# Attention steps written as 64-row matmul halves that swap PSUM banks, and exponentials with or without a bias operand

## The chip, the cores and the metric

The kernel runs on all 8 cores of one Trainium2 chip. The batch of 16 sequences is split, two sequences to a core, and the cores do not talk to each other. The metric is the device time of one execution in microseconds (us), which is that of the slowest core. TensorE has a granted clock that the profile lists as a share of full speed: 1.00 is the 2.4 GHz level and 0.50 the 1.2 GHz level.

## The reference, cut to what matters

```python
x = x + _layernorm(_L0_attn_ref(_layernorm(x), wq, bq, wk, bk, wv, bv, wo, bo))
x = x + _layernorm(_L0_ffn_ref(_layernorm(x), w1, conv_w, conv_b, w2))
...
# attention: x is (16, 2048, 1024), 16 heads of 64
q = jnp.einsum('bsd,hde->bhse', x, wq) + bq      # k and v alike
scores = jax.nn.softmax(jnp.einsum('bhse,bhte->bhst', q, k) / sqrt(64), axis=-1)
att = jnp.einsum('bhst,bhte->bhse', scores, v)
...
# feed-forward: 1024 -> 4096 -> 1024
h = silu(conv3(bit_linear(x, w1)))               # int8 activations, ternary weights
y = bit_linear(h, w2)
```

The ternary form of a weight matrix is its values divided by the mean of their magnitudes, rounded and cut to -1, 0 and 1; so all of a matrix must be read once for the mean before a value can be rounded.

## The kernel before

A core works through its two sequences, each in three parts: an attention part, an output projection with layernorm, and the feed-forward part. The function `_attention` writes the first of them, and only that one is touched. It is called once for each of the two sequences (`s` is 0 or 1) and gives each engine a function with its own program: `sync` (SP, which starts DMAs), `gpsimd` (POOL), `tensor` (TensorE), `vector` (VectorE, DVE in the rows) and `scalar` (ScalarE, ACT in the rows). The order on each engine is the order in which its function is written. Between the engines there are only semaphores, on which an instruction waits for a count; no scheduler moves anything.

The 16 heads are taken as 8 pairs. A pair of heads is 128 rows of a matmul: the first head in rows 0 to 63, the second in rows 64 to 127. A pair has 64 steps (`t` runs over 8 x 64 of them, `u` is the step in the pair), one for each of 4 blocks of 512 queries and, inside a block, 16 tiles of 128 keys. A block is thus 16 steps. In one step TensorE does this:

- `scores(t + 2)` (line 408): two matmuls with 64 rows each, one for each head, into the two halves of a score buffer of 1024 columns in PSUM. There are two such buffers (`scp`), so the scores two steps ahead wait until ScalarE has read the exponentials of step `t` (`ex`).
- `project(...)` (line 365): one of the 128 matmuls with 128 rows that make q and k of the next pair, eight of which add up to one output of 512 columns in one of two PSUM banks (`bank`).
- `attv(t)` (line 423): two matmuls with 128 rows, one for each head, which add the exponentials times the values into the accumulator `acc` (psa in the rows). One extra column of ones among the values gives the sums that softmax divides by. The first of a block waits until VectorE has copied the accumulator of the block before (`taken`).

Once in 8 steps `sum_squares` (line 373) adds up the squares of the q or k just made. ScalarE takes the exponential of one step's 1024 columns at a time (line 660), with a bias operand `small(p, 13)`, and writes it to one of four tiles (`exps`). The bias is a shift for the whole pair that keeps the exponentials from overflowing:

```python
v.tensor_scalar(small(p, 12), small(p, 11), -1.02, 80.0, ALU.mult, ALU.add)
v.tensor_scalar_min(small(p, 13), small(p, 12), 0.0)
```

Here `small(p, 11)` is the root of the product of the largest sum of squares of q and that of k, which `shift_a` multiplies, `bound_root` on GpSimd takes the root of, and `shift_b` turns into the shift. VectorE has these tasks in the step loop of `vector`: `take` at the end of a block (line 569, two copies of the accumulator), `qk_evac` for each output of the projection (lines 517 or 520, then the squares, line 525), `largest` (line 531, the maximum of a row of squares), `invert` and `scale` (lines 494 and 501, the division by the sums, which SyncE has moved through memory since `take`).

In the first sequence alone VectorE also makes the feed-forward weights ternary, twice in a block: `magnitude` (line 575) in the first half of the 512 steps, which reads a tile of 2048 columns and sums its magnitudes, and `to_ternary` (lines 594 and after, two passes over such a tile) in the second half. GpSimd loads the tiles (`load_w`) and stores the ternary ones (`store_f8`). The loop of TensorE stands thus:

```python
for t in range(T):
    p, u = t // 64, t % 64
    if t + 2 < T:
        scores(t + 2)
    if u < 56:
        if p + 1 < NPAIR:
            project(p + 1, u + 8)
...
    attv(t)
```

## Time and profile before

| what | us |
|---|---|
| three runs, device time | 2726.6, 2774.9 (the median), 2859.85 |
| the profiled execution, device time | 2721.9 |
| its span on the slowest core, first to last instruction | 2720.4 |
| spans of the eight cores | 2706.7 to 2720.4 |
| TensorE busy | 2426.4 (89% of the span) |
| ScalarE busy | 1808.1 (66%) |
| VectorE busy | 1835.2 (67%) |
| GpSimd busy | 605.7 (22%) |

The profile is of one execution on its slowest core. The mean granted clock of TensorE in it is 0.960. The busy times are averages over stages of different kinds, so they don't tell by themselves which engine paces which stage; the rows by stage, further down, do. A busy TensorE counts the time from the start of its matmuls to their modelled ends, and its records in a row show the start and the length of a group of them.

### The profile page before, as it was taken

What the parts mean: (1) busy time and instruction counts of PE and PEld (TensorE: products, weight loads), DVE (VectorE), ACT (ScalarE), POOL (GpSimd) and SP (SyncE); (2) the same over time, 40 slices, a digit from 0 to 9 for tenths busy, and PEclk for the clock granted to TensorE, in tenths of its full rate; (3) what the DMA queues carried; (4) which work ended last, traced back from release to release, by engine and by line L of the source; (5) the groups of instructions that cost most, each with busy time, mean ns of one, the idle gap of its engine ahead of it and who ended that gap; (6) DMA issues with size and microseconds to landing.
All of it is one profiled execution on the core that took longest, in us unless ns stands there. A gap on an engine that the chain in (4) does not pass through costs nothing. (4 is left out here: it accounts for less than half of the span.)

```text
span 2720.4 us, 38498 instructions; the slowest of 8 cores (2706.7 to 2720.4 us)
## 1 busy us (share of the span) xinstructions
PE 2426.4 (89%) x11618; PEld 935.2 (34%) x11618; DVE 1835.2 (67%) x2605; ACT 1808.1 (66%) x1812; POOL 605.7 (22%) x553
## 2 busy tenths in 40 slices
PE   4989999999876979999889999999998787999986
PEld 2422222222233434444343222222222343444432
DVE  4667777777686868778755455455546867787773
ACT  2288988888845855555123999999995666556431
POOL 1100001333354012333540000000002600223345
PEclk9999999999997989999999999999999888999998
DMA  7643333454544211221545000000012431111112
GB/s 157 129 123 121 124 121 132 135 154 143 186 139 146 89 39 47 86 78 55 124 145 88 17 13 17 17 13 17 17 47 77 140 131 48 55 62 70 63 62 77
DMA packets 76581, 238.32 MB, mean 88 GB/s; under 512 B 8032, under 2 KB 16352, under 8 KB 76128
## 3 DMA queue, kind: packets, MB, share of 16 engines
q0 software_dynamic: 41696, 126.36, 15.8%
q1 hardware_dynamic: 34688, 109.51, 12.2%
q8 instruction: 102, 1.67, 0.2%
q14 instruction: 95, 0.78, 0.1%
HBM read 210.94 MB, written 42.21 MB: 93 GB/s over the span
## 5 line engine op out<-in xcount | busy, mean ns | idle before, releaser
L660 ACT ACTIVATE s_pt<-psc,s_bnd 128x1024 bf16<-128x1024 f32 x1024 | 1096.9, 1119 | 134.9 <-PE psc L408 111.4
L423 PE MATMUL psa<-s_pt,s_vsb 128*65 128x512 bf16 (+1 forms) x2048 | 628.6, 384 | 38.1 <-DVE s_ivfm L569 33.6
L1071 PE MATMUL psc<-s_w2q,s_gact 128*128 128x512 fp8e4 x2048 | 459.6, 384 | 20.4 <-POOL s_gact L1327 11.2
L408 PE MATMUL psc<-s_qk 64*128 64x512 bf16 x2048 | 403.8, 390 | 26.5 <-ACT s_pt L660 20.3
L1282 ACT ACTIVATE s_gact<-s_hb,cb_sb,cw_sb 128x512 bf16<-128x512 bf16 x256 | 187.5, 803 | 304.8 <-DVE s_hb L1134 304.7
L365 PE MATMUL psb<-s_xn,s_xqfm 128*128 128x512 bf16 x1024 | 380.5, 393 | 3.8 <-DVE s_bnd L531 3.7
L1327 POOL CAST s_gact<-s_yi 128x1024 bf16<-128x1024 int16 x128 | 181.1, 1442 | 679.1 <-DVE s_yi L1198 679.0
L1071 PEld LDWEIGHTS psc<-s_w2q,s_gact 128*128 128x128 bf16 x2048 | 202.2, 99 | 269.6 <-issue 36.2
L423 PEld LDWEIGHTS psa<-s_pt,s_vsb 128*65 128x65 bf16 (+1 forms) x2048 | 211.7, 110 | 202.4 <-issue 104.1
L1036 PE MATMUL psa<-s_xqfm,s_w1g 128*128 128x512 bf16 x1024 | 245.9, 393 | 19.7 <-DVE s_sgb L1190 10.8
L408 PEld LDWEIGHTS psc<-s_qk 64*128 64x128 bf16 x2048 | 101.7, 93 | 461.5 <-issue 461.5
L494 DVE RECIPROCAL s_ivfm<-s_ivfm 128x512 f32<-128x512 f32 x64 | 214.2, 3347 | 47.9 <-DMA s_ivfm<-sums 47.7
L1036 PE MATMUL psb<-s_xqfm,s_w1g 128*128 128x512 bf16 x1024 | 234.0, 379 | 0.0
L520 DVE TENSOR_SCALAR s_qk<-psb,bk_sb 128x512 bf16<-128x512 f32 x64 | 48.0, 750 | 189.3 <-PE psb L365 189.3
L365 PEld LDWEIGHTS psb<-s_xn,s_xqfm 128*128 128x128 bf16 x1024 | 98.7, 97 | 222.8 <-issue 208.8
L1198 DVE TENSOR_TENSOR s_yi<-s_gact,s_sgb 128x1024 int16<-128x1024 bf16 x128 | 163.3, 1317 | 13.5 <-POOL s_gact L1327 12.2
L1290 ACT ACTIVATE s_s<-s_hb,cw_sb 128x512 bf16<-128x512 bf16 x256 | 162.8, 706 | 0.0
L531 DVE TENSOR_REDUCE s_bnd<-psb 128x1 f32<-128x512 f32 x128 | 87.9, 690 | 95.1 <-PE psb L373 93.4
L1036 PEld LDWEIGHTS psa<-s_xqfm,s_w1g 128*128 128x128 fp8e4 x1024 | 100.1, 100 | 141.1 <-issue 36.3
L341 POOL TENSOR_TENSOR s_bnd<-s_bnd,phalf_sb 128x1 f32<-128x1 f32 x16 | 8.8, 551 | 617.5 <-DVE s_bnd L540 617.5
L1122 DVE TENSOR_TENSOR s_hb<-psb,s_ivfm 128x1024 bf16<-128x1024 f32 x64 | 78.3, 1223 | 87.3 <-PE psb L1036 71.6
L1036 PEld LDWEIGHTS psb<-s_xqfm,s_w1g 128*128 128x128 fp8e4 x1024 | 97.7, 98 | 113.4
(120 smaller groups left out, 2741.0 us busy)
## 6 DMA issues: line engine op xcount, KB each, us to landing
s_wst<-w_t POOLq DMA_DIRECT2D x64, 1024.0 KB, 6.3
s_w1g<-w1q SPq DMA_DIRECT2D x64, 512.0 KB, 3.2
s_wst<-x SPq DMA_DIRECT2D x32, 512.0 KB, 4.2
s_ivfm<-sums SPq DMA_DIRECT2D x128, 128.0 KB, 3.0
s_xb<-x SPq DMA_DIRECT2D x32, 512.0 KB, 4.2
x2scr<-s_xb SPq DMA_DIRECT2D x32, 512.0 KB, 2.7
s_x2b<-x2scr POOLq DMA_DIRECT2D x16, 1024.0 KB, 5.2
out<-s_x2b POOLq DMA_DIRECT2D x32, 512.0 KB, 3.8
```

The costliest lines, as they stand in the source:

```text
L365: ins = t_.matmul(bank(n), wt[:, c0:c0 + 128], xn1[:, dc * S + nb * 512:dc * S + (nb + 1) * 512], start=(dc == 0), stop=(dc == DC - 1))
L408: ins = t_.matmul(scp[t % 2][:, h * 512:(h + 1) * 512], kbuf(p)[r, kt * 128:kt * 128 + 128], qbuf(p)[r, qb * 512:qb * 512 + 512], start=Tr ...
L423: t_.matmul(acc[0:rows, h * 512:(h + 1) * 512], vsb[:, v0:v1], exps(t)[:, h * 512:(h + 1) * 512], start=(kt == 0), stop=(kt == NT - 1)).th ...
L494: v.reciprocal(ivr[:, 1024:1536], ivr[:, 1024:1536]).then_inc(nrm)
L531: v.reduce_max(small(n // 8, n % 2 * 4 + n % 8 // 2), bank(n), AX.X).then_inc(sq_max)
L660: a.activation(exps(t), scp[t % 2][:], AF.Exp, bias=small(p, 13)).then_inc(ex)
L1036: ins = t.matmul(hps[h][:, (c - 2 * h) * 512:(c - 2 * h + 1) * 512], w1g[:, w0:w0 + 128], xqfm[:, x0:x0 + 512], start=(dc == 0), stop=(dc ...
L1071: ins = t.matmul(fps[:, f0:f0 + 512], gact[:, g0:g0 + 128], w2q[:, c * D + nb * 512:c * D + (nb + 1) * 512], start=(c == 0), stop=(c == HC ...
L1198: v.tensor_tensor(rounded(u), gview(W, u), bass.AP(sgb, pr * 256, [[512, 128], [0, 4], [1, 256]]), ALU.mult).then_inc(quant)
L1282: a.activation(gchunk(P, c), hrow(P, c, 1), AF.Identity, bias=sb["cb"][:, cc:cc + 1], scale=sb["cw"][:, 3 * cc + 1:3 * cc + 2])
L1290: ins = a.activation(s2[:, o:o + 512], hrow(P, c, 2), AF.Identity, scale=sb["cw"][:, 3 * cc + 2:3 * cc + 3])
L1327: g.tensor_copy(gview(W, u), rounded(u)).then_inc(cst)
```

## The change

All four kinds of matmul in the step loop become rounds. A round is two matmuls of 64 rows each, one for the upper and one for the lower 64 rows of the same operands, which write to two different PSUM banks. What was one matmul of 128 rows into one bank becomes one half in a round and the other half, with the banks swapped, in the next round: `project_round` does a q half and a k half at once, `attv_round` a half for the first head and one for the second, `squares_round` likewise. Each round that adds to a bank waits for the round that wrote it last, on new semaphores (`swap`, `opened`) or on `av`. Since q and k are now made together, the projection has 16 rounds for each block of 16 steps. The list `ROUNDS` says how many of them stand in which step: they are put into steps 8 to 15 and 0 and 1, and none into steps 2 to 7. The squares follow in step 6, and at the start of a block the attention rounds of step 0 are put off to step 1. The last step of a block without projection, in the last pair, keeps two whole matmuls (`attv_whole`).

VectorE's tasks are moved to match: both evacuations stand at step 2, both maxima at step 6, the weights of the first sequence at steps 7 and 13 (before: 6 and 14), and `shift_a` and `shift_b` some steps earlier. `take` waits for the whole block instead of for each head. GpSimd takes the root of the bound at an earlier place among its weight loads. ScalarE reads the shift of a pair into a register and branches on it: where its bits are zero, the 64 exponentials of the pair have no bias operand, otherwise they are as before.

```diff
+    swap, opened = sem("banks_left"), sem("block_opened")
+
+    ROUNDS = [(0, 1), (1, 2), (3, 1), (4, 2), (6, 1), (7, 2), (9, 2), (11, 1), (12, 2), (14, 2)] + [(0, 0)] * 6
...
-            if j % 8 == 7 and j < 63:
+            if j % 8 == 6 and j < 62:
                 bound_root(j // 8 + 1)
...
+        def project_round(d, r):
...
+            p, nb, dc = d // 4, d % 4, r // 2
+            if r == 0:
+                t_.wait_ge(sq_max, 2 * d)
+                if s == 0 and 2 * d == TOTAL_N + 2:
+                    t_.wait_ge(w_sum, 34)
+            elif d > 4 or r > 12:
+                t_.wait_ge(swap, 16 * (d - 4) + r - 12)
+            for half in range(2):
+                rows = slice(64 * half, 64 * half + 64)
+                proj = (r + half) % 2
+                c0 = proj * DC * D + dc * D + p * 128
+                ins = t_.matmul(bank(proj), wt[rows, c0:c0 + 128],
+                                xn1[rows, dc * S + nb * 512:dc * S + (nb + 1) * 512],
+                                start=(r == 0), stop=(r == 15))
+            if r < 15:
+                ins.then_inc(swap)
+            else:
+                ins.then_inc(qk_done, 2)
+
-        def attv(t):
-
+        def attv_round(t, r):
+
+
+            p, kt = t // 64, t % 16
+            if r == 0:
+                t_.wait_ge(ex, t + 1)
+                if kt == 0 and t >= 16:
+                    t_.wait_ge(taken, 2 * (t // 16))
+            swapped = (kt + (kt < 3) + r) % 2
+            v0 = (kt * NPAIR + p) * 129
+            for half in range(2):
+                rows = slice(64 * half, 64 * half + 64)
+                h = half ^ swapped
+                out, v1, v2 = (128, v0 + 1, v0 + 129) if h else (65, v0, v0 + 65)
+                ins = t_.matmul(acc[0:out, h * 512:(h + 1) * 512], vsb[rows, v1:v2],
+                                exps(t)[rows, h * 512:(h + 1) * 512],
+                                start=(kt == 0 and r == 0), stop=(kt == NT - 1 and r == 1))
+            if r == 1:
+                ins.then_inc(av)
+            elif kt == 0:
+                ins.then_inc(opened)
...
         for t in range(T):
-            p, u = t // 64, t % 64
+            k, d = t % 16, (t + 8) // 16 + 4
+            r0, n = ROUNDS[(k + 8) % 16]
...
+            squares = k == 6 and t // 16 + 4 < 4 * NPAIR
+            if n and k == 0:
+                project_round(d, r0)
             if t + 2 < T:
                 scores(t + 2)
...
+            if n == 2 and k:
+                project_round(d, r0)
+            if squares:
+                squares_round(t // 16 + 4, 0)
+            if k == 1:
+                attv_round(t - 1, 0)
+            elif k == 2:
+                t_.wait_ge(opened, t // 16 + 1)
+                attv_round(t - 1, 0)
+            elif k == 3:
+                t_.wait_ge(av, t - 2)
+                attv_round(t - 1, 0)
+                attv_round(t, 0)
+            elif k and (k < 15 or n):
+                t_.wait_ge(av, t - 2 if k == 4 else t - 1)
+                attv_round(t, 0)
+            if n == 1 and k < 15:
+                project_round(d, r0)
+            if k == 4:
+                attv_round(t - 2, 1)
+            if k == 15 and not n:
+                t_.wait_ge(av, t - 1)
+            if k >= 2:
+                attv_round(t - 2 if k in (2, 3) else t - 1, 1)
+            if n == 2:
+                project_round(d, r0 + 1)
+            elif n and k == 15:
+                project_round(d, r0)
+            if k == 15 and n:
+                t_.wait_ge(av, t)
+                attv_round(t, 1)
+            elif k == 15:
+                attv_whole(t)
+            if squares:
+                squares_round(t // 16 + 4, 1)
...
-                v.wait_ge(av, 2 * (16 * b + 15) + h + 1)
+                v.wait_ge(av, 16 * b + 16)
...
-            if u % 8 == 0 and p + 1 < NPAIR:
-                qk_evac(8 * (p + 1) + u // 8)
-            if u % 8 == 4 and p + 1 < NPAIR:
-                largest(8 * (p + 1) + u // 8)
-                if u == 60:
+            if t % 16 == 2 and p + 1 < NPAIR:
+                qk_evac(8 * (p + 1) + u // 16 * 2)
+                qk_evac(8 * (p + 1) + u // 16 * 2 + 1)
+            if t % 16 == 6 and p + 1 < NPAIR:
+                largest(8 * (p + 1) + u // 16 * 2)
+                largest(8 * (p + 1) + u // 16 * 2 + 1)
+                if u == 54:
                     shift_a(p + 1)
+            if u == 58 and p + 1 < NPAIR:
+                shift_b(p + 1)
...
-                if t % 8 == 6 and t < T // 2:
-                    magnitude(t // 8)
-                elif t % 8 == 6:
-                    to_ternary(t // 8 - 32)
+                if t % 16 in (7, 13):
+                    w = t // 16 * 2 + (t % 16 == 13)
+                    if t < T // 2:
+                        magnitude(w)
+                    else:
+                        to_ternary(w - 32)
...
+        def exponentials(p, shifted):
+            for t in range(64 * p, 64 * p + 64):
+                if t >= 4:
+                    a.wait_ge(av, t - 3)
+                a.wait_ge(sc, t + 1)
+                if shifted:
+                    a.activation(exps(t), scp[t % 2][:], AF.Exp, bias=small(p, 13)).then_inc(ex)
+                else:
+                    a.activation(exps(t), scp[t % 2][:], AF.Exp).then_inc(ex)
+
+        for p in range(NPAIR):
+            a.wait_ge(shift, 5 * p + 5)
+            bits = a.value_load(small(p, 13)[0:1, :].bitcast(I32))
+            with a.If(bits == 0):
+                exponentials(p, False)
+            with a.Else():
+                exponentials(p, True)
```

On TensorE, in the step loop of the first sequence, two steps stand like this before. psc is a score buffer, psb the banks of projection and squares, psa the accumulator; s_qk holds q and k, s_pt the exponentials, s_vsb the values, s_xn_84 the normed input and s_xqfm the projection weights, which share their memory with a later tensor.

```order
L408 MATMUL psc<-s_qk 128x512 [waits s0p3_exp_done]
L408 MATMUL psc<-s_qk 128x512
L365 MATMUL psb<-s_xn_84,s_xqfm 128x512
L423 MATMUL psa<-s_pt,s_vsb 65x512 [waits s0p3_exp_done]
L423 MATMUL psa<-s_pt,s_vsb 128x512
L408 MATMUL psc<-s_qk 128x512 [waits s0p3_exp_done]
L408 MATMUL psc<-s_qk 128x512
L365 MATMUL psb<-s_xn_84,s_xqfm 128x512 [waits s0p3_squares_max]
L423 MATMUL psa<-s_pt,s_vsb 65x512 [waits s0p3_exp_done]
L423 MATMUL psa<-s_pt,s_vsb 128x512
```

One step of the changed program, the tenth of a block, stands like this.

```order
L448 MATMUL psc<-s_qk 128x512 [waits s0p3_exp_done]
L448 MATMUL psc<-s_qk 128x512
L387 MATMUL psb<-s_xn_84,s_xqfm 128x512 [waits s0p3_banks_left]
L387 MATMUL psb<-s_xn_84,s_xqfm 128x512
L467 MATMUL psa<-s_pt,s_vsb 128x512 [waits s0p3_attv_done,s0p3_exp_done]
L467 MATMUL psa<-s_pt,s_vsb 65x512
L467 MATMUL psa<-s_pt,s_vsb 128x512
L467 MATMUL psa<-s_pt,s_vsb 65x512
L387 MATMUL psb<-s_xn_84,s_xqfm 128x512 [waits s0p3_banks_left]
L387 MATMUL psb<-s_xn_84,s_xqfm 128x512
```

Each row is now a half of 64 rows. The step has five rounds, two of them of projection, and its first attention round waits for the last round of the step before, while other steps of the block have three rounds and no projection.

On VectorE, one block of the first sequence, from copy to copy, stands like this before, while the weights are averaged. s_ivfm holds the copies of the accumulator, s_sq the squares, s_bnd the maxima, s_wst a tile of the feed-forward weights.

```order
L569 COPY s_ivfm<-psa 128x512
L517 TENSOR_SCALAR s_qk<-psb,bq_sb 128x512
L525 TENSOR_TENSOR s_sq<-s_qk 128x512
L531 TENSOR_REDUCE s_bnd<-psb 128x1
L575 TENSOR_REDUCE s_wsum<-s_wst 128x1
L520 TENSOR_SCALAR s_qk<-psb,bk_sb 128x512
L525 TENSOR_TENSOR s_sq<-s_qk 128x512
L494 RECIPROCAL s_ivfm<-s_ivfm 128x512
L501 TENSOR_TENSOR s_attn<-s_ivfm 64x512 x2
L531 TENSOR_REDUCE s_bnd<-psb 128x1
L575 TENSOR_REDUCE s_wsum<-s_wst 128x1
L569 COPY s_ivfm<-psa 65x512
```

The same block of the changed program stands like this.

```order
L665 COPY s_ivfm<-psa 128x512
L613 TENSOR_SCALAR s_qk<-psb,bq_sb 128x512
L621 TENSOR_TENSOR s_sq<-s_qk 128x512
L616 TENSOR_SCALAR s_qk<-psb,bk_sb 128x512
L621 TENSOR_TENSOR s_sq<-s_qk 128x512
L627 TENSOR_REDUCE s_bnd<-psb 128x1 x2
L671 TENSOR_REDUCE s_wsum<-s_wst 128x1
L590 RECIPROCAL s_ivfm<-s_ivfm 128x512
L597 TENSOR_TENSOR s_attn<-s_ivfm 64x512 x2
L671 TENSOR_REDUCE s_wsum<-s_wst 128x1
L665 COPY s_ivfm<-psa 65x512
```

The first maximum and the second evacuation have changed places, so that both maxima stand in one row ahead of the weights, the inverse, the weights again and the copies.

On ScalarE, a pair of the changed program stands like this, where the program before has 64 rows of line 660 with the bias in s_bnd and no branch.

```order
L766 TENSOR_LOAD s_bnd [waits s0p3_shift_step]
L767 COMPARE_AND_BRANCH
L762 ACTIVATE s_pt<-psc 128x1024 [waits s0p3_attv_done,s0p3_scores_done] x64
L767 UNCONDITIONAL_BRANCH
L760 ACTIVATE s_pt<-psc,s_bnd 128x1024 [waits s0p3_attv_done,s0p3_scores_done] x64
L769 UNCONDITIONAL_BRANCH
```

The wait for the shift has moved from the first exponential of a pair to the read ahead of the branch, which stands behind the last exponential of the pair before.

## Rows read from the trace of the kernel before

**Rows 1.** Windows by stage: us, busy time of each engine, granted clock, DMA.

```profile
126.00:745.00 619.00, 572.14 (x2540) 168.17 (x2540) 442.62 (x457) 548.68 (x512) 127.54 (x131) 0.98 0.43 140
...
1481.00:2063.00 582.00, 561.26 (x2537) 166.72 (x2538) 291.44 (x356) 546.83 (x513) 3.83 (x7) 0.99 0.06 19
```

**Rows 2.** Timeline of TensorE, one step of the second sequence (start us, us).

```profile
1488.39 0.39 PE L408 MATMUL psc<-s_qk 64*128 64x512 bf16 x2
1488.71 0.39 PE L365 MATMUL psb<-s_xn,s_xqfm 128*128 128x512 bf16 x1
1488.94 0.59 PE L423 MATMUL psa<-s_pt,s_vsb 128*65 128x512 bf16 x2
1489.47 0.39 PE L408 MATMUL psc<-s_qk 64*128 64x512 bf16 x2
```

**Rows 3.** Timeline where scores(0), scores(1) stand back to back.

```profile
125.23 0.60 PE L408 MATMUL psc<-s_qk 64*128 64x512 bf16 x4
```

**Rows 4.** Timeline of ScalarE in the last pair, which has no projection.

```profile
2017.88 16.19 ACT L660 ACTIVATE s_pt<-psc,s_bnd 128x1024 bf16<-128x1024 f32 x16 [0.20 <-PE psc L408]
2034.27 16.19 ACT L660 ACTIVATE s_pt<-psc,s_bnd 128x1024 bf16<-128x1024 f32 x16 [0.20 <-PE psc L408]
```

**Rows 5.** Timeline at a block's end, second sequence: who waits for whom.

```profile
1555.81 0.59 PE L423 MATMUL psa<-s_pt,s_vsb 128*65 128x512 bf16 x2
1556.10 4.13 ACT L660 ACTIVATE s_pt<-psc,s_bnd 128x1024 bf16<-128x1024 f32 x4 [1.38 <-DVE s_bnd L547]
1556.30 1.29 DVE L569 COPY s_ivfm<-psa 65x512 f32<-65x512 f32 x2 [0.40 <-PE psa L423]
...
1557.36 0.39 PE L408 MATMUL psc<-s_qk 64*128 64x512 bf16 x2 [0.95 <-ACT s_pt L660]
```

**Rows 6.** Timeline of ScalarE at the next pair's start.

```profile
1629.67 10.61 ACT L660 ACTIVATE s_pt<-psc,s_bnd 128x1024 bf16<-128x1024 f32 x10 [1.46 <-DVE s_bnd L547]
```

**Rows 7.** Source line 569 in two stretches of the first sequence.

```profile
L569 DVE COPY s_ivfm<-psa x25: 676/677/687, 209.8 to 439.4; 65x512 f32<-65x512 f32 x13, 128x512 f32<-128x512 f32 x12
...
L569 DVE COPY s_ivfm<-psa x26: 675/678/687, 439.4 to 676.8; 65x512 f32<-65x512 f32 x13, 128x512 f32<-128x512 f32 x13
```

**Rows 8.** Timeline of ScalarE: activations without a pointer operand.

```profile
867.88 1.93 ACT L857 ACTIVATE s_xqfm<-psb 128x1024 bf16<-128x1024 bf16 x2
871.37 1.02 ACT L857 ACTIVATE s_xqfm<-psb 128x1024 bf16<-128x1024 bf16 x1 [1.56 <-PE psb L781]
```

**Rows 9.** Timeline of ScalarE where the table of functions is loaded.

```profile
1479.83 1.28 ACT L660 ACT_TABLE_LOAD   x1 [29.37 <-PE psc L408]
...
1481.12 3.12 ACT L660 ACTIVATE s_pt<-psc,s_bnd 128x1024 bf16<-128x1024 f32 x3
```

**Rows 10.** Timeline of VectorE over one block of the first sequence.

```profile
509.69 3.35 DVE L494 RECIPROCAL s_ivfm<-s_ivfm 128x512 f32<-128x512 f32 x1
513.14 1.40 DVE L501 TENSOR_TENSOR s_attn<-s_ivfm 64x512 bf16<-64x512 f32 x2
514.57 0.69 DVE L531 TENSOR_REDUCE s_bnd<-psb 128x1 f32<-128x512 f32 x1
...
517.10 1.29 DVE L594 TENSOR_SCALAR s_wst<-s_wst,swcol_sb 128x2048 f32<-128x2048 f32 x1
...
519.70 1.28 DVE L569 COPY s_ivfm<-psa 65x512 f32<-65x512 f32 x2
```

**Rows 11.** Groups by line: busy us, mean ns | idle us before, releaser.

```profile
L575 DVE TENSOR_REDUCE s_wsum<-s_wst 128x1 f32<-128x2048 f32 x32 | 73.0, 2280 | 5.4 <-DMA s_wst<-w_t 5.1
```

**Rows 12.** Windows of 1.0 to 3.4 us around two waits of TensorE.

```profile
459.20:461.10 1.90, 0.00 (x0) 0.03 (x1) 1.90 (x3) 0.82 (x1) 0.60 (x1) 1.00 0.00 0
...
462.80:466.20 3.40, 3.40 (x11) 0.68 (x10) 1.17 (x3) 1.93 (x2) 1.30 (x2) 0.50 0.35 106
...
1556.40:1557.40 1.00, 0.05 (x3) 0.07 (x2) 1.00 (x2) 1.00 (x2) 0.00 (x0) 1.00 0.00 0
```

**Rows 13.** The page's DMA issues: engine, count, KB each, us to landing.

```profile
x2scr<-s_xb SPq DMA_DIRECT2D x32, 512.0 KB, 2.7
```

More of the change, by code:

```diff
@@ L369, in project, with squares_round @@
                 ins.then_inc(qk_done)
+        def project_round(d, r):
[17 more added lines that the diff above has]
+                ins.then_inc(qk_done, 2)
+        def squares_round(d, r):
+            if r == 0:
+                t_.wait_ge(qk_out, 4 * d + 4)
+            else:
+                t_.wait_ge(swap, 16 * (d - 4) + 4)
+            for half in range(2):
+                rows = slice(64 * half, 64 * half + 64)
+                proj = (r + half) % 2
+                ins = t_.matmul(bank(proj), one16[rows, :], square(proj)[rows, :],
+                                start=(r == 0), stop=(r == 1))
+            if r == 0:
+                ins.then_inc(swap)
+            else:
+                ins.then_inc(sq_sum, 2)
         def sum_squares(n):
@@ L411, in scores, with attv_whole @@
             ins.then_inc(sc)
-        def attv(t):
+        def attv_round(t, r):
+            p, kt = t // 64, t % 16
+            if r == 0:
+                t_.wait_ge(ex, t + 1)
[3 more added lines that the diff above has]
+            v0 = (kt * NPAIR + p) * 129
+            for half in range(2):
+                rows = slice(64 * half, 64 * half + 64)
+                h = half ^ swapped
[7 more added lines that the diff above has]
+                ins.then_inc(opened)
+        def attv_whole(t):
             p, kt = t // 64, t % 16
             t_.wait_ge(ex, t + 1)
+            v0 = (kt * NPAIR + p) * 129
             for h in range(2):
-                if kt == 0 and t >= 16:
-                    t_.wait_ge(taken, 2 * (t // 16 - 1) + h + 1)
-                v0 = (kt * NPAIR + p) * 129
-                rows, v0, v1 = (128, v0 + 1, v0 + 129) if h else (65, v0, v0 + 65)
-                t_.matmul(acc[0:rows, h * 512:(h + 1) * 512], vsb[:, v0:v1],
-                          exps(t)[:, h * 512:(h + 1) * 512],
-                          start=(kt == 0), stop=(kt == NT - 1)).then_inc(av)
+                out, v1, v2 = (128, v0 + 1, v0 + 129) if h else (65, v0, v0 + 65)
+                ins = t_.matmul(acc[0:out, h * 512:(h + 1) * 512], vsb[:, v1:v2],
+                                exps(t)[:, h * 512:(h + 1) * 512], start=False, stop=True)
+            ins.then_inc(av)
         def transpose(i):
@@ L453, in tensor @@
                 sum_squares((i - 7) // 2 + 1)
-        for m in range(8):
-            project(1, m)
+        t_.wait_ge(sq_max, 8)
+        for dc in range(6):
+            for proj in range(2):
+                c0 = proj * DC * D + dc * D + 128
+                t_.matmul(bank(proj), wt[:, c0:c0 + 128], xn1[:, dc * S:dc * S + 512],
+                          start=(dc == 0), stop=False)
         scores(0)
@@ L511, in qk_evac @@
             p, proj, nb = n // 8, n % 2, n % 8 // 2
-            v.wait_ge(qk_done, n + 1)
+            v.wait_ge(qk_done, n + 1 if p == 0 else n // 2 * 2 + 2)
             if p >= 2 and n % 8 == 0:
@@ L527, in largest @@
         def largest(n):
-            v.wait_ge(sq_sum, n + 1)
+            v.wait_ge(sq_sum, n + 1 if n < 8 else n // 2 * 2 + 2)
             if n >= 16:
@@ L630, in vector @@
                 scale(v, t // 16 - 1)
-            if u == 62 and p + 1 < NPAIR:
-                shift_b(p + 1)
             if s == 0 and t < T:
@@ L652, in scalar @@
         normed(a, EARLY, NT)
-        for t in range(T):
-            p = t // 64
-            if t % 64 == 0:
-                a.wait_ge(shift, 5 * p + 5)
-            if t >= 4:
-                a.wait_ge(av, 2 * (t - 4) + 2)
-            a.wait_ge(sc, t + 1)
-            a.activation(exps(t), scp[t % 2][:], AF.Exp, bias=small(p, 13)).then_inc(ex)
+        def exponentials(p, shifted):
[5 more added lines that the diff above has]
+                    a.activation(exps(t), scp[t % 2][:], AF.Exp, bias=small(p, 13)).then_inc(ex)
+                else:
+                    a.activation(exps(t), scp[t % 2][:], AF.Exp).then_inc(ex)
[6 more added lines that the diff above has]
+                exponentials(p, True)
     parts.early, parts.early_loads, parts.powers = EARLY, early_loads, powers
```

21 lines of the change are left out of this document (7 added, 14 removed).

## Prediction

> **What bounds the kernel now.** I read the windows by stage first [rows 1]. Two attention stages hold 1201 of the 2720 us of the span: the first sequence's (619 us), in which the feed-forward weights are also made ternary, and the second's (582 us), without that work. The change touches nothing else. In both, TensorE is busy over 90% and ScalarE 89 to 94%, so the next question is which paces a step. The timeline of one step answers it [rows 2]: from one pair of score matmuls to the next is 1.08 us, and every gap in it is TensorE's own: scores to projection 0.32, projection to the first attention-value matmul 0.23, that one to the second 0.21 and from there to the next scores 0.32. A matmul of 512 columns takes 0.21 to 0.23 behind one of its kind, and two pairs of 64-row halves back to back also take 0.21 a pair (0.60 less 0.39) [rows 3]. So it is not the half matmuls that are slow: each step pays about 0.1 us where it goes from 64 rows to 128, and 0.1 where it goes back. ScalarE could go faster: with no projection in its way a block of 16 exponentials takes 16.19, so one starts 1.0 after the other [rows 4]. TensorE is the bound of a normal step, with ScalarE 7% behind it.
>
> A pair of the second sequence (4 blocks of 16 steps) takes 73.57, from 1556.10 to 1629.67 [rows 5, 6], so a block is 18.4. In the first sequence, the copies of line 569 that open a block give 19.1 (229.6 over 12 blocks) while weights are averaged and 19.7 (236.8 over 12) while they are made ternary [rows 7]. There, VectorE's own work is what stretches a block.
>
> **What is removed: the change of mode.** All four kinds of matmul become pairs of 64-row halves. The work stays the same: 16 scores rounds, 32 of attention times values, 16 of projection and 2 of squares a block, 66 rounds of 0.217 = 14.3 us. The old block had the same 66 and about 32 changes of 0.1. If nothing else waited, 3.2 us a block would go.
>
> **What is removed: the bias.** An activation of the same size without any pointer operand lasts 1.02, and two of them 1.93, so one starts 0.91 after another [rows 8]; with the bias it was 1.0 [rows 4]. I take 0.91 for the new exponentials, 14.6 a block. The shift is the smaller of zero and 80 less 1.02 times the bound; worked out from the reference's inputs the bound is near 47 in the two pairs tried, so the branch without bias is taken. [...]
>
> **What is added: waits of TensorE on itself.** Since halves swap banks, a round must wait until the round that last wrote its bank is done. The nearest rows: the last attention matmuls start at 1555.81 and the copy waiting for the first of them starts at 1556.30, 0.49 later; an exponential ends 1.11 after 1556.10 and the scores that wait for it start at 1557.36, 0.15 later [rows 5]. Taking 0.09 of the 0.49 as VectorE's own start, a guess, a round can follow the one it waits for after about 0.40 + 0.15 = 0.55. In the order of the new program dependent rounds mostly stand three apart (0.65), which hides it; five a block stand two apart (0.43) where TensorE is late, at 0.1 each. One of the five falls inside a longer wait: 0.4 us. Bounds: 0 if the wait is shorter than 0.43, and 66 x 0.1 if no distance hides it.
>
> **What is added: three longer waits a block.** (1) The first attention round of a block waits until both copies of line 569 are done: 0.49 + 1.29 + 0.15 = 1.93 after the last one of the old block [rows 5], and five rounds and a self-wait (1.3) now stand between; with the start of the block's second step it leaves 0.4. (2) That lateness reaches ScalarE: there are four exponential tiles, so the fifth exponential of a block waits for the first tile's second round, which now comes a step later. Followed through steps 2 to 6, TensorE waits 0.5, 0.1 and 0.5 for exponentials, 1.1. (3) Projection restarts at step 8, after both maxima of the squares that step 6 ended: 0.49 + 1.3 + 0.15 = 1.94 after the last squares round, and TensorE is there after 1.4: 0.5. All in all 14.3 + 0.4 + 0.4 + 1.1 + 0.5 = 16.7, against ScalarE's 14.6. For the second sequence I take 16.8.
>
> **What is added: the switch at a pair.** Between pairs ScalarE now reads the shift, branches, and, as the compiled program shows, loads its table of functions at the head of each branch. A load is 1.28 and the activation follows at once (1479.83 + 1.28 = 1481.11) [rows 9]. The read and the branches are in no row. Below, zero: they run under the last exponential (0.91). [...] I take 1.0 seen, since only the excess over 0.91 shows. So 2.3; TensorE is late by 0.7 at that point anyway and then waits 1.5 for (1) and (2), which hides 1.5: 0.8 is left. The old wait for the shift at this place (1.38 and 1.46) [rows 5, 6] goes, as the shift is made 4 steps earlier; it is inside the 73.57. [...]
>
> **Second sequence.** A pair is 4 x 16.8 + 0.8 = 68.0, a gain of 5.6, seven times 39. In the last pair a block is 16.4 now [rows 4] and about 15.0 then (14.6 and 0.4); with an unhidden switch of 2.3 it gains 3. Together 42.
>
> **First sequence: VectorE closes a loop.** The new order puts both maxima at step 6, then weights, inverse and scaling, weights, and the copies, all in a row. Durations [rows 10]: maxima 1.3, weights 2.60 (517.10 to 519.70), inverse 3.45, scaling 1.43, weights 2.60, copies 1.28, together 12.7; while weights are averaged (2.28 less the overlap, 2.2 each) [rows 11] 11.9. After the copies TensorE needs 5.5 from the block's first attention round to the last squares round (20 rounds and the 1.1 of wait 2), and the two handovers cost 0.49 and 0.15. The loop is 18.8, or 18.0. TensorE's own way from the squares to the next block is 45 rounds and about 1.2 of waits, 11.0, so it stands 2.3 or 1.5 in each loop. The first 16 blocks gain 19.1 - 18.0 = 1.1 each, 18. In the next 12 the wait has a price: after 1.9 us with no matmul the granted clock fell to 0.50, the 1.2 GHz level, for 3.4 us [rows 12], while at the waits of 0.95 in the second sequence it stayed at 1.00. Half rate there lengthens the loop by 1.5, since eight rounds take twice as long and ScalarE waits for them: 20.3, 0.6 worse than 19.7, so -7. GpSimd's root of the bound moves one weight load forward in its queue, which hides: that load is for a use a block later. The pair's small operations now in the chain, 0.9 six times, take 5, the last pair gives 4. For the clock falling in a third of the first 16 blocks, whose 1.5 of wait lies between the two rows, I take off 8. That leaves 2.
>
> **Sum.** 42 + 2, less 3 for two table loads ahead of the output projection: 41 us. The profiled execution took 2721.9 (span 2720.4 and 1.5 around it), so **2681 us**, -1.5%. That execution is the fast end: the lowest of the three runs is 2726.6 and their median 2774.9, and I forecast the fast end. Over 2% either way is about what this kernel's measurement tells from no change: 2667 and 2776.
>
> **Rivals.** (A) The loop of the first sequence doesn't bind and the waits hide: blocks of 15.3 in the second sequence (ScalarE's 14.6 and a little) and 17.5 in the first give 28 x 3.1 + 28 x 1.9 - 14 = 126, 2596; this and the way to the forecast's edge is its stretch, 2596 to 2655. For it: VectorE idles 290 of 582 us in the second sequence [rows 1]. Against: the chain in the first is one of durations, not of waits. (B) The loop binds harder: the clock falls in most blocks of both sequences, 1.5 more in 28 + 14 blocks: 2744. For: new short waits in each block; against: at 0.95 it didn't fall. (C) Slower: the switch. [...] It turns the result at 1.0 + 41/14 = 3.9 us a switch. [...] (D) The halves don't run side by side when they accumulate: rounds cost 0.43, and it is slower than (C). Against: the score halves already run so [rows 3], and the new rounds differ only in adding to their bank.
>
> **How the numbers follow.** Forecast 0.50, between 2655 and 2705 (the self-waits from none to 1 us a block, the switch from 0 to 2); A 0.25; B 0.13; C 0.09; D 0.03. The range of 8 in 10 goes from 2615, which leaves out less than half of A, to 2745, where B ends. Faster by over 2%: A's 0.25 and 0.15 of the forecast's lower edge, 0.40; slower: C and D beyond 2776, 0.09; within: 0.51.
>
> **What would show it.** Score rounds followed 0.22 later by others; exponentials of 1.02, 0.91 apart in the last pair; blocks of 16.8 in the second sequence and 18 to 20 in the first, with TensorE waiting for line 665 (the old 569) there; ScalarE idle by 1 to 3 us at each pair. I am wrong if the first sequence's blocks fall near 16.5, if switches show over 4 us, or if rounds are 0.4 apart at full clock.

## Result and the profile after

The changed kernel took 2703.7 to 2704.4 us; the ratio to the kernel before is 0.9912, with a 95% interval of 0.9883 to 0.9941. So it is faster by 0.9%, which is clear of the noise and less than the 2% that the prediction set for a faster kernel. From profiled execution to profiled execution it gained 18 us (2721.9 to 2703.7) of the 41 forecast: inside the range, with less than half of the gain. All times here and below are of runs in which no die ran at a lower granted clock than the other, and where that happened in a profiled execution (e2 and e10) stretches are taken from the undisturbed cores 4 to 7. Where the gain went, as medians over the cores of times between exponentials in the two profiles:

| stretch | before | after | forecast of the difference |
|---|---|---|---|
| to the first exponential | 125.8 | 130.8 | 0 |
| first sequence's exponentials | 614.2 | 614.0 | -2 |
| between the sequences | 737.4 | 740.3 | +3 for both ends |
| second sequence's exponentials | 581.4 | 552.4 | -42 |
| to the end | 654.8 | 655.6 | (in the +3) |

The stretches add up to a gain of 20.5, not 18, since each is the median of eight cores and the time is that of the slowest.

The windows of both attention stages, which answer to [rows 1] (us, then busy time of TensorE, its weight loads, VectorE, ScalarE and GpSimd, the granted clock, DMA share, GB/s):

```profile
132.00:751.00 619.00, 527.93 (x4036) 223.60 (x4038) 439.26 (x457) 504.57 (x520) 133.24 (x131) 0.95 0.43 140
1490.00:2046.00 556.00, 509.62 (x4036) 219.09 (x4036) 288.30 (x358) 504.80 (x520) 3.83 (x7) 0.99 0.06 20
```

TensorE fell from 572 to 528 busy us in the first and from 561 to 510 in the second: the changes of mode are gone from both. In the first the span gained nothing from it, and the clock fell from 0.98 to 0.95. The timeline of TensorE in a step with two projection rounds (start us, us) answers to [rows 2]:

```profile
1874.81 0.41 PE L448 MATMUL psc<-s_qk 64*128 64x512 bf16 x2
1875.04 0.39 PE L467 MATMUL psa<-s_pt,s_vsb 64*65 64x512 bf16 x2
1875.26 0.39 PE L387 MATMUL psb<-s_xn,s_xqfm 64*128 64x512 bf16 x2
1875.47 0.39 PE L467 MATMUL psa<-s_pt,s_vsb 64*65 64x512 bf16 x2
1875.69 0.40 PE L448 MATMUL psc<-s_qk 64*128 64x512 bf16 x2
```

Every round follows the last after 0.21 to 0.23, whatever its kind. The waits of the new order in the second sequence (TensorE's timeline, where it waits), which answer to [rows 5]:

```profile
1870.44 0.39 PE L448 MATMUL psc<-s_qk 64*128 64x512 bf16 x2 [0.22 <-ACT s_pt L762]
...
1873.30 0.39 PE L387 MATMUL psb<-s_xn,s_xqfm 64*128 64x512 bf16 x2 [0.30 <-DVE s_bnd L627]
...
1882.85 0.41 PE L467 MATMUL psa<-s_pt,s_vsb 64*128 64x512 bf16 x2 [0.24 <-DVE s_ivfm L665]
...
1887.60 0.39 PE L448 MATMUL psc<-s_qk 64*128 64x512 bf16 x2 [0.22 <-ACT s_pt L762]
```

They are of the three forecast kinds, and from 1870.44 to 1887.60 the block takes 17.16. A smaller kind of wait has no releaser in the rows. Here two rounds start 0.33 after the one before instead of 0.21 to 0.23:

```profile
1881.14 0.39 PE L387 MATMUL psb<-s_xn,s_xqfm 64*128 64x512 bf16 x2
1881.35 0.39 PE L448 MATMUL psc<-s_qk 64*128 64x512 bf16 x2
1881.68 0.39 PE L387 MATMUL psb<-s_xn,s_xqfm 64*128 64x512 bf16 x2
1881.89 0.39 PE L448 MATMUL psc<-s_qk 64*128 64x512 bf16 x2
1882.22 0.39 PE L387 MATMUL psb<-s_xn,s_xqfm 64*128 64x512 bf16 x2
```

Both are projection rounds with one other round between them and the projection round before, and they follow that one by 0.54. Now ScalarE's timeline at three pair changes, which answers to [rows 6, 9]:

```profile
273.24 4.99 ACT L762 ACTIVATE s_pt<-psc 128x1024 bf16<-128x1024 f32 x5 [0.27 <-PE psc L448]
282.30 1.28 ACT L762 ACT_TABLE_LOAD   x1 [4.08 <-issue]
283.60 3.82 ACT L762 ACTIVATE s_pt<-psc 128x1024 bf16<-128x1024 f32 x4
...
1556.27 3.07 ACT L762 ACTIVATE s_pt<-psc 128x1024 bf16<-128x1024 f32 x3
1561.44 1.28 ACT L762 ACT_TABLE_LOAD   x1 [2.10 <-PE psa L467]
...
1770.39 4.98 ACT L762 ACTIVATE s_pt<-psc 128x1024 bf16<-128x1024 f32 x5 [0.28 <-PE psc L448]
1775.39 1.28 ACT L762 ACT_TABLE_LOAD   x1
1776.68 3.77 ACT L762 ACTIVATE s_pt<-psc 128x1024 bf16<-128x1024 f32 x4
```

At 1775.39 the load follows the last exponential at once, and from the start of the last exponential of the pair to that of the next is 2.33 us. At 282.30 ScalarE stands 4.08 for "issue", that is for nothing the profile shows (the shift that it reads there was ready at 275.4, on VectorE's timeline); at 1561.44 the wait is put down to TensorE, but the record behind the jump itself comes 2.6 after the jump's, where it takes 0.4 at 1775.39. Below, a record that comes so much later is called late. On every core 9 of the 14 pair changes are of the long kind (3.9 to 7.3 us from exponential to exponential), always the same nine: six in the first sequence, and the first three in the second. The short five take 2.33 to 2.6, about what the kernel before took there (2.5 to 2.6 mostly, waiting for the shift).

What ScalarE waits for at a long change can be read from its own program's DMA queue, q14, which the page lists as kind "instruction" (119 packets, 0.97 MB, so 8 KB each). From e1 to e4 and e10, which differ in ScalarE's program alone, its count goes from 95 to 97 and 127, while that of the other such queue, q8, stays at 132. Here is all that the DMA queues moved from the jump at 1558.38 to the late record at 1560.91, and then, at a short change, from the jump at 1774.35 to 1775.08, when the read behind it was done:

```profile
DMA packets 1, 0.01 MB, mean 3 GB/s; under 512 B 0, under 2 KB 0, under 8 KB 0
q14 instruction: 1, 0.01, 1.4%
...
DMA packets 0, 0.00 MB, mean 0 GB/s; under 512 B 0, under 2 KB 0, under 8 KB 0
```

It is the same at all changes of all cores: in each of the 72 long ones exactly one packet of q14 starts between the jump and the read behind it, 0.6 to 4.0 after the jump, and the read follows that start after 1.4 to 2.3; in the 40 short ones there is none, and the packet before had started 0.7 us or more ahead of the jump.

VectorE's timeline in a block of the first half, from maxima to copies, and TensorE's wait for them, which answer to [rows 10]:

```profile
234.67 1.29 DVE L627 TENSOR_REDUCE s_bnd<-psb 128x1 f32<-128x512 f32 x2 [2.85 <-PE psb L404]
...
245.15 1.27 DVE L665 COPY s_ivfm<-psa 65x512 f32<-65x512 f32 x2
```

```profile
228.49 0.41 PE L467 MATMUL psa<-s_pt,s_vsb 64*128 64x512 bf16 x2 [1.16 <-DVE s_ivfm L665]
...
246.57 0.41 PE L467 MATMUL psa<-s_pt,s_vsb 64*128 64x512 bf16 x2 [1.15 <-DVE s_ivfm L665]
```

From wait to wait is 18.08. The loop is there, with a wait of 1.15. VectorE also stands 2.85 ahead of the maxima. The opening of the first sequence on core 0 (TensorE's timeline, then ScalarE's):

```profile
122.74 0.41 PE L413 MATMUL psb<-s_sq,s_one 128*128 128x512 bf16 x1 [0.88 <-DVE s_sq L621]
124.09 5.28 PE L517 MATMUL psb<-s_xn,s_xqfm 128*128 128x512 bf16 x12 [0.94 <-DVE s_bnd L627]
129.31 0.82 PE L448 MATMUL psc<-s_qk 64*128 64x512 bf16 x4
...
129.99 1.28 ACT L762 ACT_TABLE_LOAD   x1 [32.29 <-PE psc L448]
131.29 1.94 ACT L762 ACTIVATE s_pt<-psc 128x1024 bf16<-128x1024 f32 x2
```

Twelve whole projection matmuls stand ahead of the first scores where there were eight (scores at 127.24 on this core before), they wait for all maxima of the first pair, and they run at half the rate (0.43 apart instead of 0.21 to 0.23; the granted clock from 124.09 to 129.30 is 0.50, and that of the eight before was 0.57). Then the load at the head of the first pair's branch stands between the scores and the first exponential. The kernel before has no load there: its first exponential starts 0.5 to 0.7 after the first scores, that of the changed kernel 1.8 to 2.0.

### The profile page after: what moved, and what is told of

The parts are those of the page before. It is cut to its first block and busy times, and to the rows that moved or that the text cites. A ratio compares the mean times of both kernels' runs of the same rounds, so it can differ in the third digit from the quotient of the medians.

```text
span 2702.1 us, 46235 instructions; the slowest of 8 cores (2685.6 to 2702.1 us)
## 1 busy us (share of the span) xinstructions
PE 2327.6 (86%) x14630; PEld 1042.9 (39%) x14630; DVE 1830.7 (68%) x2605; ACT 1724.3 (64%) x1829; POOL 611.3 (23%) x553
## 5 line engine op out<-in xcount | busy, mean ns | idle before, releaser
L762 ACT ACTIVATE s_pt<-psc 128x1024 bf16<-128x1024 f32 x1024 | 991.1, 1030 | 139.0 <-PE psa L467 83.6
L467 PE MATMUL psa<-s_pt,s_vsb 64*128 64x512 bf16 (+1 forms) x4056 | 670.4, 387 | 47.4 <-DVE s_ivfm L665 40.6
L448 PE MATMUL psc<-s_qk 64*128 64x512 bf16 x2048 | 418.2, 389 | 75.1 <-ACT s_pt L762 67.7
L387 PE MATMUL psb<-s_xn,s_xqfm 64*128 64x512 bf16 x1744 | 353.8, 384 | 15.6 <-DVE s_bnd L627 15.5
L467 PEld LDWEIGHTS psa<-s_pt,s_vsb 64*128 64x128 bf16 (+1 forms) x4056 | 199.6, 101 | 289.0 <-issue 246.6
L448 PEld LDWEIGHTS psc<-s_qk 64*128 64x128 bf16 x2048 | 126.1, 94 | 280.5 <-issue 253.0
L387 PEld LDWEIGHTS psb<-s_xn,s_xqfm 64*128 64x128 bf16 x1744 | 109.0, 93 | 154.1 <-issue 142.1
L665 DVE COPY s_ivfm<-psa 65x512 f32<-65x512 f32 (+1 forms) x128 | 82.0, 680 | 112.0 <-PE psa L467 92.1
L345 POOL TENSOR_TENSOR s_bnd<-s_bnd,phalf_sb 128x1 f32<-128x1 f32 x16 | 14.4, 902 | 593.1 <-DVE s_bnd L636 593.1
```

The source lines that it names most:

```text
L387: ins = t_.matmul(bank(proj), wt[rows, c0:c0 + 128], xn1[rows, dc * S + nb * 512:dc * S + (nb + 1) * 512], start=(r == 0), stop=(r == 15))
L448: ins = t_.matmul(scp[t % 2][:, h * 512:(h + 1) * 512], kbuf(p)[r, kt * 128:kt * 128 + 128], qbuf(p)[r, qb * 512:qb * 512 + 512], start=Tr ...
L467: ins = t_.matmul(acc[0:out, h * 512:(h + 1) * 512], vsb[rows, v1:v2], exps(t)[rows, h * 512:(h + 1) * 512], start=(kt == 0 and r == 0), s ...
L762: a.activation(exps(t), scp[t % 2][:], AF.Exp).then_inc(ex)
```

## Experiments

Ratios are to the kernel before. Stretches are medians over the cores of the profiled execution, in us, from first to last exponential.

| run | device time, us | ratio (95%) | first sequence | second |
|---|---|---|---|---|
| changed kernel | 2703.7 to 2704.4 | 0.991 (0.988 to 0.994) | 614.0 | 552.4 |
| e1 | 2686.2, 2687.3 | none | 607.6 | 542.6 |
| e2 | 2700.2 to 2701.9 | 0.989 (0.987 to 0.991) | 614.9 | 552.2 |
| e3 | 2720.6 to 2741.0 | 0.999 (0.997 to 1.002) | 615.9 | 576.4 |
| e4 | 2692.3 to 2693.3 | 0.986 (0.983 to 0.988) | 609.5 | 545.6 |
| e10 | 2723.1 (one) | none | 620.8 | 563.0 |
| e5 | 2696.3 to 2699.1 | 0.989 (0.985 to 0.993) | 613.9 | 551.9 |
| e6 | 2664.8 to 2678.2 | 0.979 (0.975 to 0.982) | 586.7 | 552.5 |
| e8 | 2656.6 to 2665.1 | 0.976 (0.972 to 0.979) | 583.2 | 552.0 |
| e9 | 2658.6 to 2664.3 | 0.976 (0.972 to 0.980) | 571.2 | 555.5 |
| e11 | 2657.7 to 2662.7 | 0.973 (0.970 to 0.977) | 573.5 | 549.6 |

**e1, no branch and no bias.**

```diff
-            bits = a.value_load(small(p, 13)[0:1, :].bitcast(I32))
-            with a.If(bits == 0):
-                exponentials(p, False)
-            with a.Else():
-                exponentials(p, True)
+            exponentials(p, False)
```

> The changed kernel with ScalarE's read of the shift and its branch taken out: all exponentials are without bias, whatever the shift (the shift is left out of the computation; it is zero for these inputs). Theory 1 (the jump): in the trace of the changed kernel the last exponential of a pair and the first of the next start 2.33 us apart at 5 of 14 pair changes and 3.95 to 7.0 apart at the other 9, where the next record behind the jump comes 2.1 to 5.2 us late; blocks without a pair change are at their own bound. Then all 14 go to about 1.0 to 1.4; the second sequence falls from 553 to about 535 and the first from 614 to about 585: 2655 to 2665. Theory 2 (hidden): those waits lie mostly beside the copies and the fifth exponential's wait, and VectorE's loop binds all the same: 2690 to 2700.

Pair changes fell to 0.9 to 1.3 us as theory 1 has it, but only 17 us came of it, between the two. In the second sequence 9.8 came back (18 expected), in the first half of the first 12.7; in its second half pairs got no shorter (240.8 to 242.6 for three, and 67.2 to 72.8 for the last), so that the first sequence gained 6.4 in all (29 expected).

**e2, the halves alone** (as e1, with `exponentials(p, True)`).

> The changed kernel with the bias in every exponential and no read and no branch: the halves alone. Theory 1 (the exponentials' 0.09 us doesn't bound a block, the jump does): within 12 us of the run without branch and bias, almost all of it in the two last pairs, which have no projection: 2665 to 2675. Theory 2 (the bias matters: ScalarE's 16 starts of 1.0 and its 2.3 of gaps in a block add up to 18.3): blocks of the second sequence of 18 or more, 2690 to 2710.

Blocks with projection stay near where theory 1 puts them: a pair of the second sequence takes 69.5 instead of 68.6, 0.2 a block. The last pair loses 3.6 (62.1 to 65.7). So of the second sequence's 9.6 a good half, 6, lies in the pairs with projection, not almost nothing. With the first sequence that makes 14, a little over the bound of 12. The halves alone give 0.9887, which can't be told from the whole change's 0.9912: the branch gave back all that the bias's removal is worth.

**e3, the old order without bias** (the argument `bias` left out at line 660).

> The kernel before with no bias in any exponential and no branch (the shift is left out; it is zero for these inputs): the other part alone. Theory 1 (TensorE bounds a step of 1.08 us): blocks of the second sequence stay at 18.3 and only the last pair's fall from 16.4 to about 15: 2715 to 2725 in its profiled execution, at most 10 below the kernel before. Theory 2 (ScalarE binds a part of each step): blocks fall by 0.5 or more, 2690 to 2705.

Theory 1 as to the blocks: the second sequence gains 5.0, of which 4.4 in the last pair, and a pair with projection 0.1. The whole can't be told from no change, and the profiled execution, at 2728.8, missed the 2715 to 2725.

**e4, a short jump, and e10, a longer one.**

```diff
-        def exponentials(p, shifted):
-            for t in range(64 * p, 64 * p + 64):
+        def exponentials(p, shifted, n=64):
+            for t in range(64 * p, 64 * p + n):
...
-                exponentials(p, True)
+                exponentials(p, True, 4)      # e10: 128
```

> The changed kernel, but the branch with bias, which is not taken, has 4 exponentials instead of 64, so that the jump over it is short (the case of a shift below zero is left out). Read, branches and loads of the table stay. Theory 1 (the long jump makes the engine fetch its program): every pair change is like the 5 short ones now, 2.3 us; the second sequence falls from 553 to about 543, the first by 15 to 25: 2670 to 2685. Theory 2 (the read, the branch or the load of the table is what is slow): the 9 long pair changes stay at 4 us and more, 2700 to 2706.

> The changed kernel, but the branch with bias, which is not taken, has 128 exponentials instead of 64, so that the jump over it is twice as long (in the case of a shift below zero too many exponentials are left to run). If the length of the jump is what makes the next record late, all 14 pair changes are late now, by 2 us and more, the 5 that took 2.33 too, the second sequence goes from 552 to about 557 or more, and ScalarE's queue of instructions moves about 24 packets more than the 119 of the changed kernel. If the program's place, not the length, decides, again about 9 of 14 are late and the second sequence stays near 552.

With 4 exponentials jumped over, all 14 changes on all cores take 2.33 to 2.41, with the same read, branches and loads. With 128, all 14 are long (4.1 to 10.2) and the second sequence is 10.6 longer. ScalarE's timeline of e4 at the change at which the changed kernel stood 4.08, and of e10 at one that was short there (the changed kernel's load follows at 203.54 an exponential that ends at 203.49):

```profile
273.19 4.98 ACT L762 ACTIVATE s_pt<-psc 128x1024 bf16<-128x1024 f32 x5 [0.27 <-PE psc L448]
278.19 1.28 ACT L762 ACT_TABLE_LOAD   x1
```

```profile
199.47 5.00 ACT L762 ACTIVATE s_pt<-psc 128x1024 bf16<-128x1024 f32 x5 [0.20 <-PE psc L448]
208.47 1.28 ACT L762 ACT_TABLE_LOAD   x1 [4.00 <-issue]
```

So it is the length of the jump that decides whether changes are late, and the wait is for the program: in e4 no packet of q14 starts between a jump and the read behind it at any of 112 changes, in e10 one or two do at every one. At 64 exponentials the length does not say which changes are late; there it is whether the packet had come before the jump. The nine are the same in e5 and e6, which leave ScalarE's program alone. No run moved the program without changing its length. The expected count of packets was off: q14 moved 95 without a branch (e1), 97 in e4, 119 in the changed kernel, but 127 in e10, not 143. Of the 0.19 MB more in the changed kernel 12 KB fall on each of 16 jumped-over branches; 128 exponentials instead of 64 add 8 packets more, where the first 64 had added 24. e4 gains 11.7 us over the changed kernel, less than theory 1 expected (2670 to 2685): 6.8 in the second sequence and 11.1 in the first half of the first, but -2.4 in the next three pairs and -4.8 in the last, so that the first sequence keeps 4.5 of the 15 to 25 expected.

**e5, scores first** (the two calls of `scores` moved ahead of the wait and the 12 matmuls).

> The changed kernel with the first two pairs of score matmuls ahead of the 12 projection matmuls that open the loop, instead of behind them and behind the wait for the first pair's maxima. Theory 1 (these 12 matmuls and that wait are what moved the first exponential from 125.8 to 130.8 us and lengthened the stretch between the sequences from 737.4 to 740.3): ScalarE starts 3 to 5 us earlier in each sequence, but the 12 matmuls still stand ahead of the third scores, so 1 to 3 us of each come back: 2697 to 2702. Theory 2 (what comes later waits for TensorE's matmuls all the same): nothing comes back, 2703 to 2705.

Theory 1, at 2697.5: the first exponential starts at 127.7, and the stretch between the sequences is 737.4 again. The 6.7 us are of the size that the two openings had lost. The first opening stays 1.9 over the kernel before, 1.28 of it the load at the head of the first branch; in e8, which has the same order and no branch, the first exponential starts at 125.8, as before.

**e6, the weights apart.**

```diff
-                if t % 16 in (7, 13):
+                if t % 16 in (7 if t == T // 2 + 7 else 3, 13) and t != T // 2 + 3:
```

> The changed kernel with one of the two weight tasks of a block at step 3 instead of 7, into VectorE's wait of 2.85 us ahead of the maxima. Theory 1 (in the first sequence VectorE's tasks from the maxima to the copies close a loop with TensorE, and the clock falls where TensorE waits for the copies): without 2.2 or 2.6 us of it blocks go from 18.1 and about 20 to 17.2 and 17.5, and the granted clock stays at 1.00 in the second half: the first sequence from 614 to between 570 and 585, 2660 to 2675. Theory 2 (the loads and stores of the weights pace the first sequence, or TensorE's jumps of ScalarE alone do): the first sequence stays over 605, 2695 or more.

Theory 1, a little short: the first sequence gains 27, not 29 to 44, with the long jumps still in it. Twelve blocks of the second half take 226.1 instead of 240.8, 18.8 each and not 17.5, and the clock still falls there, but for 15 us instead of 34. Theory 2, that the loads and stores of the weights pace it, falls.

**e8, bias, scores first and weights apart.**

> The bias in every exponential and no branch, with both edits (scores first, one weight task at step 3). If the first sequence's loop was VectorE's and the jumps are gone, its blocks are 17.3 to 17.6 as in the second: the first sequence about 560 to 570, the second 552, in all 2640 to 2655. If loads and stores of the weights pace it, the first sequence stays over 600: 2685 to 2700.

Windows over three pairs of the second half, of the changed kernel and of e8, show the loop opened:

```profile
438.00:680.00 242.00, 205.84 (x1558) 88.22 (x1558) 171.93 (x195) 190.10 (x196) 80.69 (x72) 0.93 0.46 141
```

```profile
445.00:655.00 210.00, 185.65 (x1466) 80.31 (x1463) 167.52 (x187) 189.82 (x183) 77.91 (x74) 0.98 0.53 161
```

The first window holds three pairs with their loads (196 records of ScalarE), the second a little less than three (183). As medians over the cores, twelve blocks take 218.6 instead of 240.8, 18.2 a block instead of 20.1, and the granted clock is back at 0.98. The first sequence lies 13 to 23 above what was expected; on the slowest core three blocks of the first half take 22, one waiting for its weights' load, and in the two others `invert` waits 4.4 and 4.8 for the sums' DMA.

**e9, a branch for each block of 16** (with both edits).

> The changed kernel with both edits and the branch once a block of 16 steps instead of once a pair of 64, so that the jump is a quarter as long, and there are four times as many branches and loads of the table. By the theory that long jumps are what is slow, no block start shows a late record over 1 us, each costs the 1.3 us of a load of the table, which mostly lies in ScalarE's wait at a block's start: 5 to 10 us below the run with the bias and both edits. If the branch or the load itself was slow, 56 block changes cost 1 us or more each, 40 us above it.

No record is late by 1 us in 62 block changes (2.33 to 2.6 from exponential to exponential on every core), so a jump over 16 exponentials doesn't wait. The device time is e8's, not 5 to 10 less: the loads of the table add 3.5 in the second sequence. The median first sequence is 12 shorter, that of the slowest core 4.5 (582.2 against 586.7).

**e11, the branch at the last pair alone** (with both edits, the first block's weight task left at step 7).

> The bias in seven pairs and the read with the branch at the last pair alone, both edits (scores first, one weight task at step 3, in the first block at 7). The last pair of a sequence goes from 66.7 to about 63 to 64, less about 1.5 for its one switch: the second sequence from 552.0 to about 549, the first by as much and up to 4 at its first block, in all 5 to 10 us below the run with the bias everywhere and both edits. If the jump at the end is late too, it falls behind the last exponential, where the output projection waits for TensorE: nothing.

The second sequence gains 2.4, near the 3 expected, and the first 9.7; but the stretch to the end, 654.4 in e8, is 660.6 here, 1.4 of it a load of the table ahead of the output projection and the rest in the feed-forward part, which no run explains. By the device's time it can't be told from e8. Against the kernel before e8, e9 and e11 are the fastest, 2.4 to 2.7% below it.

## Why the prediction was wrong

**Right: what is removed.** Halves that add up run side by side like the score halves (0.21 to 0.23), which ends rival D, and the bias hardly paced a block with projection (0.2 us a block in the new order by e2, nothing in the old by e3).

**Wrong: the switch at a pair**, "I take 1.0 seen", of which 0.8 was left. No run shows the 1.0, or a time for the read and the branches alone. In its place the runs show that read, branches and load without a late record cost 1.29 more than no switch (2.33 less 1.04 in e1), which is the load's own 1.28, well hidden: pairs of 69.1 in e4 against 68.6 in e1. But at 9 of 14 jumps the read of the shift comes 2.1 to 5.6 us after the jump, where 0.45 is normal. That is the slow switch of rival C, and e4, e10 and the packets of q14 show that it waits for the program, for which the sum has no term. Its price was 11.7 us in all (e4), 0.8 for each of 14 switches, and not the 2.9 (3.9 less the 1.0 taken) from which C turns the result. The runs add a size: jumps over 16 exponentials never waited (e9, 2.33 to 2.6 us from exponential to exponential), over 64 in nine of 14, over 128 always. By an estimate from the 0.19 MB more that q14 moved for 16 branches, 64 exponentials are 12 KB, and that was not a safe length.

**Left out: the opening.** The part on what is added has no term for the 12 matmuls and the wait for all maxima ahead of the first scores, nor for the load at the head of the first pair's branch. In the table the first opening is 5.0 longer; from the last squares matmul to the first scores it takes 5.4 to 6.7 instead of 3.6 to 4.1, and the load adds 1.28. In the second sequence, where the kernel before has a load too, the first scores come about 2 us later. e5 got 6.7 back.

**Right: the loads ahead of the output projection**, taken at 3. From the last exponential to the first row of ScalarE behind it are 10.66 in both sequences instead of 9.35 and 9.05, 2.9 in all. The table's 0.8 at the end holds one of them, beside differences in the feed-forward part.

**Mis-sized: TensorE's waits on itself**, 0.4 us a block. In the block from 1870.44 to 1887.60, 66 rounds of 0.217 make 14.3, and 2.8 are waits instead of 2.4: copies 0.4, maxima 0.5 and exponentials 1.1 as forecast, and about 0.8 in six places of 0.1 to 0.2 ahead of rounds with no other releaser. Four of the six start 0.54 to 0.56 after the round before on their bank, as near as the estimate of 0.55, so the price of one was right; the other two start 0.65 after it, for which the trace shows no cause. That is 17.2 instead of 16.8, and e1's pairs without a switch, at 68.6 to 68.9, say the same: some 11 us over 28 blocks. About 5 of it came back, since the switch without a late record costs less than forecast, so that e4's second sequence is 6 over the forecast (545.6 against 581.4 less 42). This is read from the trace; no run took these waits away.

**Right by errors that cancel: the first sequence.** The loop was forecast at 18.0 and came at 18.1; the clock did fall in the second half (45 us at 0.50 there, 19 before), and its blocks are 20.1 against 20.3. e6 and e8 show that VectorE's order closed the loop. Without late jumps the first half would have gained 11.5 (e4, 294.3 against 305.8); the jumps took 11.1 of it. In the second half a short jump gains nothing: it begins 11 sooner in e4 and takes 7 longer. That fits a loop that VectorE paces there, but no run shows why it takes so much longer. In all the late jumps cost the first sequence 4.5, and without them it would have gained 4.7 instead of the 2 forecast.

By the stretches, then, the 41 lose 11.3 to the jumps (6.8 and 4.5), 6.4 to the openings (5.0, and 2.9 less the 1.5 forecast for a load) and 6.2 to the waits, and win 2.7 in the first sequence and 0.7 at the end. That leaves 20.5, the gain of the medians; the slowest core has 18. Of the other rivals, B did not come: the second sequence's clock stayed at 0.99. A was wrong for this kernel, since the loop did bind; with one weight task moved (e8, e9, e11) the times lie at 2657 to 2665, just above its range.

## What to carry to other kernels

Keep the branch that is not taken short (here 4 or 16 exponentials never made the read behind the jump late, and 64 did at nine of 14), or put it where its engine waits anyway, and count first what it saves (here 14 us with no branch, and nothing with it). When one engine's tasks are put in a row to free another, follow the row back to its own start: a loop through both engines set the block here, and a task moved into the waiting engine's gap was worth more (26 to 39 us, e6) than the change (18). And a loop that is written anew has an opening: cost what now stands ahead of its first step.

## What the runs showed of the hardware

A jump can wait for its engine's program. In the changed kernel the read behind the jump comes 2.1 to 5.6 us after it at 72 of 112 changes, and in each of these waits one 8 KB packet of the engine's own instruction queue starts; at the other 40 it comes after 0.4 to 0.8 us, and no packet starts. A late record comes 2.1 to 2.7 us after the jump where DMA moves 20 GB/s, and 2.4 to 5.6 where it moves 140; the two go together here, and no run sets the DMA's load apart. Which jumps are late is the same on all eight cores. A load of the table between two exponentials costs its 1.28 us and no more (2.33 from exponential to exponential with it, 1.04 without). Packets come for the code that is jumped over as well: 24 more than without a branch (95, e1) where 64 exponentials are jumped over, 2 more where 4 are (e4), and 32 more where 128 are (e10), so not in step with its length. In the block from 1870.44 four rounds of halves followed the round before on their bank after 0.54 to 0.56 where only one other stood between, and two after 0.65.
